# Reordered dense groups, later LayerNorm sum and a 12-chunk attention ring in a fused attention and channel-mix layer

## The diff under test

The fillers of a block stand in a new order: kinds that VectorE empties (K, Q, O, v) mostly alternate with kinds that ScalarE empties (V, r, k). The sum s moves from the 27th place in the list to the 32nd (step 27 to step 33 of its block), q from step 35 to 39. The last Q of a block moves from step 18 to step 16; the four loads of x follow it in steps 17, 18, 19 and 20, where they stood in 19, 21, 23 and 25. Squares, centring, and the residual loads get new steps, and the attention output ring has 12 chunks of 512 columns instead of 10. The first K of the next block moves from step 40 to step 42, right behind the last multiplication of the normalization (steps 40 and 41, before 36 and 37), and the first two r from steps 8 and 9 to steps 1 and 3.

```diff
-NATT = 10
+NATT = 12
...
-    order = [("K", 4, 8), ("V", 4, 8), ("r", 0, 2), ("O", 0, 4), ("Q", 4, 8), ("O", 4, 8), ("r", 2, 6), ("s", 0, 1),
-             ("r", 6, 8), ("k", 0, 4), ("q", 0, 1), ("k", 4, 8), ("K", 0, 4), ("v", 0, 2), ("V", 0, 4), ("v", 2, 4),
-             ("Q", 0, 4), ("v", 4, 8)]
+    order = ("K4 r0 K5 r1 K6 V4 K7 V5 Q4 V6 Q5 V7 O0 Q6 O1 Q7 r2 O2 r3 O3 r4 O4 r5 O5 r6 O6 r7 O7 k0 k1 k2 s0 k3 k4 k5 k6 k7 "
+             "q0 v0 v1 K0 v2 K1 v3 K2 V0 K3 V1 Q0 V2 Q1 V3 Q2 v4 Q3 v5 v6 v7").split()
...
-        for kind, lo, hi in order:
+        for kind, n in ((word[0], int(word[1])) for word in order):
...
 def x_step(b, p):
-    return FIRST if b == 0 else step_of("Q", b - 1, 7) + 1 + 2 * p
+    return FIRST if b == 0 else step_of("Q", b - 1, 7) + 1 + p
 def res_step(b, n):
-    return (64 * b + 47 + 2 * n + (n > 1)) if n < 4 else 64 * b + 60 + 2 * (n - 4)
+    return step_of("v", b, n) + 3 if n < 4 else max(step_of("v", b, n) + 1, 64 * b + 51 + 2 * n)
 def sq_step(b, c):
-    return -21 if b == 0 else 64 * (b - 1) + 28 + c // 2
+    return -21 if b == 0 else 64 * (b - 1) + (26, 27, 29, 31)[c // 2]
 def cent_step(b, c):
-    return -19 if b == 0 else 64 * (b - 1) + 29 + c // 2
+    return -19 if b == 0 else step_of("s", b, 0) + 1 + c // 2
```

More of the change, by code:

```diff
@@ L146, in fillers @@
                 fb = b - 1
-            elif kind in "sq" or (kind in "KVQ" and lo == 0):
+            elif kind in "sq" or (kind in "KVQ" and n < 4):
                 fb = b + 1
[L149 to L157, removed]
+            if fb == NBLK:
+                continue
+            st = j * 16 // 15
+            if b == LASTB and j > 26:
+                st = 28 + (j - 26) * 34 // 18
+            if fb >= 0:
+                out.append((64 * b + st, kind, fb, n))
+            j += 1
     out += [(64 * NBLK + 5 + n, "O", LASTB, n) for n in range(8)]
```

## The program it belongs to

```python
# x: [16, 2048, 1024] float32
xn = layernorm(x)
# attention: 16 heads of 64, causal, rope on q and k, softmax over 2048 keys
K, Q, V = split(xn @ W_kqv.T, 3)
Q, K = rope(Q), rope(K)
attn = softmax(mask(Q @ K.T / sqrt(64))) @ V
A = attn @ W_o.T
# channel mix: the token before, gates and squared relu
prev = concat([0, xn[:, :-1]])
xr = mu_r * xn + (1 - mu_r) * prev
xk = mu_k * xn + (1 - mu_k) * prev
F = sigmoid(xr @ W_r.T) * (square(relu(xk @ W_k.T)) @ W_v.T)
return x + A + F
```

## Where the time went without the edit

| what | value |
|---|---|
| time, median of 3 | 1955.85 us (1950.11 to 1957.96) |
| profiled execution, its own time | 1941.55 us |
| its span, slowest core | 1940.0 us (cores 1911.2 to 1940.0) |
| TensorE busy | 1533.8 us, 79% |
| VectorE busy | 1204.3 us, 62% |
| ScalarE busy | 870.6 us, 45% |
| GpSimd busy | 360.3 us, 19% |
| granted TensorE clock, this core | 0.900 of full speed |
| DMA engines, both data queues | 69.5% + 18.0% of the span |

### One profiled run, no edit

How to read it: one execution, slowest core, us unless ns; L and a number is a source line. 1 busy time by engine, 2 the same in 40 slices (tenths; PEclk the granted TensorE clock), 3 DMA queues, 4 the chain that set the end, 5 groups by cost and what they waited for, 6 DMA issues and landing times.

```text
span 1940.0 us, 32276 instructions; the slowest of 8 cores (1911.2 to 1940.0 us)
## 1 busy us (share of the span) xinstructions
PE 1533.8 (79%) x8690; PEld 683.0 (35%) x8832; DVE 1204.3 (62%) x1746; ACT 870.6 (45%) x1632; POOL 360.3 (19%) x458
## 2 busy tenths in 40 slices
PE   3849897887877877787779799788786887888876
PEld 1413342333333433333334344334333343333332
DVE  3627664776656676577675557486565768665563
ACT  1324353544445445455544334354344544545541
POOL 4124213310131000131011510141003210001101
PEclk8979998999889988889879899899898998987876
DMA  9998999896988978977978678979589897887795
GB/s 152 162 181 179 180 190 212 169 180 130 179 176 168 177 129 196 181 155 151 172 144 181 142 157 181 205 155 189 110 185 180 168 176 143 185 173 141 156 164 106
DMA packets 695565, 323.06 MB, mean 167 GB/s; under 512 B 615504, under 2 KB 660576, under 8 KB 695392
## 3 DMA queue, kind: packets, MB, share of 16 engines
q1 hardware_dynamic: 643712, 272.72, 69.5%
q0 software_dynamic: 51680, 48.25, 18.0%
HBM read 169.88 MB, written 31.46 MB: 104 GB/s over the span
## 4 chain that ended last, share of the span: by engine, by line
PE 53%; issue 12%; DVE 12%; DMA 10%; ACT 6%; SPq 5%; POOL 2%; DVEq 0%; another core or an unknown queue 0%; ACTq 0%; POOLq 0%
PE ps L628 28%; PE ps L650 8%; PE ps L616 5%; PE ps L692 5%; DMA xn<-x 4%; SPq L427 4%; DMA pt<-pbuf 3%; DVE nm L830 2%; PE ps L639 2%; PE ps L605 2%; ACT pbuf L910 1%; DVE xn L750 1%; PE ps L640 1%; POOL f L480 1%; ACT pbuf L916 1%
## 5 line engine op out<-in xcount | busy, mean ns | idle before, releaser
L910 ACT ACTIVATE pbuf<-ps,nm 128x128 bf16<-128x128 f32 (+11 forms) x384 | 365.6, 953 | 353.5 <-DVE nm L830 317.7
L830 DVE TENSOR_REDUCE nm<-ps 128x1 f32<-128x128 f32 (+11 forms) x384 | 388.3, 1016 | 141.4 <-PE ps L655 138.9
L650 PE MATMUL ps<-ktil,q 64*128 64x512 bf16 (+3 forms) x1280 | 363.3, 370 | 104.4 <-ACT pbuf L910 58.5
L628 PE MATMUL ps<-f,wbuf 128*128 128x512 bf16 x1469 | 384.7, 400 | 36.3 <-ACT tmp L935 9.8
L628 PE MATMUL ps<-xn,wbuf 128*128 128x512 bf16 x985 | 272.9, 420 | 60.2 <-DVE xn L753 12.9
L489 POOL CAST rb<-rec 128x256 bf16<-128x256 f32 (+1 forms) x96 | 49.3, 514 | 1060.2 <-DVE rec L856 1060.1
L914 ACT ACTIVATE pbuf<-ps,nm 128x1024 bf16<-128x1024 f32 x128 | 142.5, 1113 | 189.6 <-DVE ps L840 188.9
L840 DVE TENSOR_SCALAR_CACHE_REDUCE ps<-ps,nm 128x640 f32<-128x640 f32 (+3 forms) x128 | 139.8, 1092 | 132.7 <-PE ps L655 128.4
L650 PEld LDWEIGHTS ps<-ktil,q 64*128 64x128 bf16 x1280 | 82.5, 95 | 377.0 <-issue 360.4
L692 PE MATMUL ps<-pt,vtok 128*64 128x256 bf16 (+2 forms) x2048 | 178.2, 306 | 44.7 <-DMA pt<-pbuf 34.4
L628 PEld LDWEIGHTS ps<-f,wbuf 128*128 128x128 bf16 x1536 | 136.8, 101 | 214.3 <-issue 82.7
(11 more groups left out here) (69 smaller groups left out, 1454.4 us busy)
## 6 DMA issues: line engine op xcount, KB each, us to landing
wbuf<-wtmp SPq DMA_DIRECT2D x196, 512.0 KB, 4.4
y<-f POOLq DMA_DIRECT2D x32, 512.0 KB, 5.3
wtmp<-wbuf SPq DMA_DIRECT2D x28, 512.0 KB, 7.2
xn<-x POOLq DMA_DIRECT2D x32, 256.0 KB, 9.1
pt<-pbuf SPq DMA_TRANSPOSE x512, 4.4
f<-x POOLq DMA_DIRECT2D x64, 128.0 KB, 5.1
wbuf<-wkqvt POOLq DMA_DIRECT2D x12, 512.0 KB, 13.6
mapblk<-ropemaps SPq DMA_DIRECT2D x8, 512.0 KB, 10.5
```

The costliest lines, as they stand in the source:

```text
L628: mm = e.matmul(out, wb[:, ci, 128 * fc2:128 * fc2 + 128], rhs, start=(ci == 0), stop=(ci == CH - 1))
L650: mm = e.matmul(ps[:, co:co + N], qs, kt3[r:r + 64, h // 2, 512 * chn:512 * chn + N], start=True, stop=not D)
L830: e.tensor_reduce(out=nm[:, u:u + 1], in_=ps[:, co:co + kext], axis=AX.X, op=OP.max, negate=True).then_inc(v_max, 1)
L910: e.activation(P[:, 0:kext], ps[:, co:co + kext], AF.Exp, bias=nm[:, u:u + 1], scale=1.0, accum_out=l0[:, u:u + 1]).then_inc(a_exp, 1)
```

## Expected

TensorE was taken to set the pace in most of the kernel, and a transfer where the change acts. The terms 64 + 14 + 12 - 20 - 12 - 10 = 48 us less gave 1908 us, between 1878 and 1942.

## Measured

The kernel now needs 0.78% less time.

| what | before | after |
|---|---|---|
| time, median of 8 runs | 1951.64 us | 1938.55 us |
| ratio after / before | | 0.9922, 95% interval 0.9902 to 0.9943 |
| profiled execution, its own time | 1941.55 us | 1944.58 us |
| mean span of the 8 cores in it | 1926.1 us | 1925.3 us |

The change makes the kernel 0.8% faster, some 15 us (1951.64 x 0.0078). The direction was forecast, but 48 us were. The profiled execution of before happens to be 10 us shorter than its median and that of after 6 us longer than its own, so the two traces look equally long. What follows from them is where time moved, not how much was won in all. Executions in which the cores of one die ran long at a lower clock, such as one of 1999.70 us here, count in the medians of this document but not in its ratios.

A forecast was written before the change was run, and what follows sets the result against it.

The forecast's parts named there:

- the half clock behind it: After the wait for x, the sum's matmuls take 631 ns where warm ones take 380; forecast gain 14 us.
- These 64 us go.: At the LayerNorm sum, TensorE's waits for the last x load in seven blocks vanish; forecast gain about 64 us.
- 10 us more of these waits: Transposes, already waited for 34.4 us, get less slack when the pace rises; forecast loss 10 us.
- The first K behind the LayerNorm: The next block's K, one step behind the LayerNorm's last multiplication, waits about 3 us in seven blocks; forecast loss 20 us.
- the first r behind the mixing: The first r in step 1 waits for mixing ending in step 0, 1.5 us in 8 blocks; forecast loss 12 us.
- Alternating kinds: One engine empties a bank while the other works; the rotation's 40.3 us wait for VectorE shrinks; forecast gain 12 us.
- The way to the other side: K waits 8 us in seven blocks, r 4 in eight, freed time becomes transpose waits: 1968 us; chance of slower 0.08.

## Looking back

### Why the forecast had the direction and missed the size

The forecast was 48 us less; measured were 15 us less (ratio 0.9922, 0.9902 to 0.9943). The main cause of the miss is that TensorE's wait for the x loads, with the half clock behind it, was counted as 78 us won. The wait went, but the 12 of a block's 64 steps in which it stood and which follow it became only 46 us shorter, and without the rest of the change its removal brought less: 16 and 24 us in the two kernels that tried it.

**"These 64 us go."** This is the step that failed. The forecast took the wait of the LayerNorm sum for x, about 64 us in seven blocks, and 14 us more for the half clock behind it, both in full. The wait did go: 70.4 us before and 15.6 after, as means of the eight cores. In the changed kernel the four steps in which it stood (24 to 27 of each block's 64) take 72 us less, but the eight behind them 26 more, which leaves 46 of the 78. With only the sum moved to its later step, in the old, grouped order, the kernel took 1946.14 us (ratio 0.9918), 16 us less. With the old order kept and the x loads sent to a spare tile for which TensorE does not wait, it took 1932.13 us against 1950.6 us (0.9878), 24 us less. Neither is the wait alone: the first moved fillers of K, v and r too, and in the second GpSimd waited some 70 us for these loads. So the term of 64 + 14 = 78 us measures between 16 and 46, by the kernel in which it is taken, and in none the whole.

Where the time goes is shown in part. In the changed kernel the DMA engines' share is 1.00 to 1.19 in steps 20 to 35 of the seventh block, where before it fell to 0.59 right behind the sum. TensorE's waits for transposes in steps 28 to 35 rose from 0.9 to 14.5 us, as means of six cores. While TensorE stood still for x, the transposes could catch up; when it no longer stands still, it meets some of them unfinished. The forecast had a term for this, 10 us more of these waits; over the whole kernel they grew by 1.4 us only (33.6 to 35.0), since in the four steps of the sum they fell from 16.8 to 1.3. With the x loads left out as well as the wait, the kernel took 1890.62 us, 66 us less than before. The 42 us between this and the kernel with the spare tile are the loads' traffic and GpSimd's wait for them together; how they divide stays open. The Trainium skill, in Perfetto Trace Analysis under "What "DMA-bound" means", names specific ones of the 16 DMA engines as one of the things on which a DMA-bound kernel is bound. The trace agrees that they are full in steps 20 to 35, by their mean share, and not in steps 0 to 3 of the same block, whose share is 0.53; no run here shows whether single ones bind.

**The first K behind the LayerNorm, 20 us, and the first r behind the mixing, 12 us.** Both waits came. In the trace the first K's wait grew by 12 us (5.7 to 17.8) and r's is 22.5 us, 35 us together where 32 were forecast. With both fillers moved some steps later the kernel took 1903.92 us, a ratio of 0.9770 against the change's 0.9922, so they cost 30 us. With r alone moved later it took 1921.1 us (0.9888, with an interval that overlaps the change's; but over the executions the cores' mean span is 1910 us against the change's 1926), with K alone 1922.21 us (0.9858). The terms were right in sum, because the one was too large and the other too small, which is luck; the two waits are the second reason why the change brings so little: without them it would have been 2.3%.

The wait for r also costs clock. In the changed kernel steps 0 to 3 of all blocks hold 91 us at the lower of the two clock levels (1.2 GHz), where the kernel before has 41; with r alone moved later they hold 45, as means of the eight cores. In TensorE: Matmul & The Clock Gate, under "What's actually happening", the Trainium skill says of this clock that "the default state is throttled, and activity releases the throttle"; the trace agrees, in that these steps lose clock with one idle stretch of 1.7 to 5.8 us a block more and get it back without it. Over the kernel the time at half clock did not fall but rose from 375 to 394 us, as a mean of the cores.

**Alternating kinds, 12 us.** The rotation's wait for VectorE's products fell by 34.7 us in the two pages (40.3 to 5.6), but dense groups of K, O and v took some of it over: the total of TensorE's waits for banks that VectorE or ScalarE empties did not fall. The whole order is better than that, though. With the two new waits out it gains 45 us (0.9770). How these divide between the wait for x and the rest of the change (alternation, the earlier last Q and the longer ring) no run shows: if the wait is worth the 24 us of the kernel with the spare tile, 21 us belong to the rest; if it is worth the 46 us of the changed kernel's own steps, nothing does. The kernel with only the sum moved in the old, grouped order took 1946.14 us (0.9918), 16 us less than before. It has neither of the two new waits and gained 29 us less than the new order without them, a sign that the rest is worth something; no more than a sign, since it moved fillers of its own. By steps, 16 to 19 lose 27 us and 8 to 15, to which Q moved, take 20 more.

The new sum is 45 - 30 = 15 us. It closes by its making, since both terms come from the same two kernels.

**The way to the other side** that was named, K and r waiting 8 and 4 us a block and the freed time turning into waits for transposes, happened in kind: the waits of K and r grew by 12 and 22.5 us in all, and transposes are waited for in steps where they were not. Each part is smaller than it would have had to be.

### What to carry to other kernels

A wait in a profile is not the gain of its removal; here 78 us of wait and half clock brought 16 to 46. Look at what catches up during it: if the DMA engines are full beside the idle engine and have room right behind it, part of the wait can come back as waits for other transfers, and leaving bytes out of that stretch can bring more than moving the wait (66 us here against 16 and 24). When an experiment takes a wait from one engine, look whether it gave it to another: here GpSimd took it over, and ScalarE waited longer for its gates. When groups are reordered, keep a step or two between an operation and the producer on an engine that runs behind; a group put right behind its producer cost 1.5% here in two places, and moving it by two or three steps won that back.

### What the runs showed of the hardware that was not expected

28 loads of 256 KB, 7.3 of 323 MB of the kernel's transfers (315.71 MB without them), cost 42 us when only GpSimd waited for them, in stretches where the share of the DMA engines is about 1.1; its wait, some 70 us a core, may be part of that cost. Eight waits of TensorE, one a block and 22 us in all, came with 50 us more at the lower clock in those steps (41 to 91 us), and 46 of them went with the waits (45 us).
